# Convolution taps that read the projection's sum in PSUM, a third sum buffer, and the state product ahead of the output projection

### What does this kernel compute?

```python
u = _layernorm(x, ln_w, ln_b)
zxbcdt = u @ in_proj_w.T
xBC = zxbcdt[..., D_INNER:D_INNER + CONV_DIM]
xc = jnp.pad(xBC.transpose(0, 2, 1), ((0, 0), (0, 0), (D_CONV - 1, 0)))
xc = jax.lax.conv_general_dilated(xc, conv_w[:, None, :], (1,), 'VALID', feature_group_count=CONV_DIM, ...)
xBC = jax.nn.silu(xc.transpose(0, 2, 1) + conv_b)
...                                  # scan over tokens with decay dA: y
y = y * jax.nn.silu(z)
y = y * jax.lax.rsqrt(jnp.mean(y * y, -1, keepdims=True) + EPS) * gamma
return x + y @ out_proj_w.T
```

### Which lines change?

ScalarE no longer copies the sum to SBUF. It writes the last tap, with a bias that carries all constants, straight from PSUM into the sum buffer `cv`, of which there are three; VectorE adds the other three taps from PSUM, each to the columns where its shifted source lies in this block. What the first three columns lack is added by a small operation of 3 columns, from a table that is made once for all ten tiles of a block (`edge`). The PSUM bank is given back after the last of these taps. The constants of that table are made once at the start. The scheduler's durations follow; taps 1 to 3 are no longer in `SHARED`, its look-ahead goes from 6 to 4, and in TensorE's line the state product stands before the output projection of the chunk before.

```diff
-AHEAD, AHEAD_M = 12, 6
+AHEAD, AHEAD_M = 12, 4
-SHARED = {"DVE": {"tap1", "tap2", "tap3", "low", "low_v", "null_arg", "null_split", "y_low"},
+SHARED = {"DVE": {"low", "low_v", "null_arg", "null_split", "y_low"},
...
-            add("PE", 2.6, step, [("turn", a, CK - 1), ("slice_low", PIECE_OF[b])], [("single", [("raw", a, b)])])
+            add("PE", 2.6, step, [("turn", a, CK - 1), ("slice_low", PIECE_OF[b])], [("single", [("tap2", a, b)])])
...
-            add("ACT", 1.1, ("raw", i, ct), [("conv", i, ct), before, raw_before, ("logits_out", i), ("bias_get", PIECE_OF[ct])])
-            add("DVE", 0.42, ("tap0", i, ct), [("raw", i, ct), before] if before else [("raw", i, ct)])
-            for t in range(1, TAPS):
-                add("DVE", 0.75, (f"tap{t}", i, ct), [(f"tap{t - 1}", i, ct)])
+            add("ACT", 0.72 if i % 2 else 0.92, ("tap3", i, ct), [("conv", i, ct), before, ("bias_get", PIECE_OF[ct])] + ([] if i % 2 else [last(("edge", i - 1))]))
+            add("DVE", 0.78, ("tap0", i, ct), [("tap3", i, ct)] + ([("edge", i)] if i % 2 else []))
+            for t in (1, 2):
+                add("DVE", 0.69, (f"tap{t}", i, ct), [(f"tap{t - 1}", i, ct)])
...
+            if not last and not ends(ch):
+                yield ("state", ch)
+                yield 1.72
             if ch:
                 yield ("proj", ch - 1)
...
-            if not last and not ends(ch):
-                yield ("state", ch)
-                yield 1.72
             yield ("intra", ch)
...
+            def edge_(i):
+                q.wait_ge(S.halo, NCT * (i // 2 + 1))
+                q.wait_ge(S.cv0, 2 * NCT * (i - 1))
+                for e_, k, n in ((edge, 0, 3), (edge1, 1, 2), (edge2, 2, 1)):
+                    ve.tensor_tensor(e_[:, :, 0:n], halo[:, :, 3 - n:], taps[:, :, k:k + 1].to_broadcast([P, NCT, n]), ALU.mult).then_inc(*own.up())
+                q.wait_ge(*own.now())
+                ve.tensor_tensor(edge[:, :, 0:2], edge[:, :, 0:2], edge1[:, :, 0:2], ALU.add).then_inc(*own.up())
+                q.wait_ge(*own.now())
+                ve.tensor_tensor(edge[:, :, 0], edge[:, :, 0], edge2[:, :, 0], ALU.add).then_inc(S.edge, 1)
             def tap0(i, ct):
...
-                ve.tensor_scalar(c_[:], r_[:, 0:BLK], taps[:, ct, 0:1], conv_bias[:, ct:ct + 1], ALU.mult, ALU.add).then_inc(S.cv0, 1)
+                ve.tensor_tensor(c_[:, 0:3], c_[:, 0:3], (edge if i % 2 else edge_first)[:, ct, 0:3], ALU.add).then_inc(S.cv0, 1)
+                ve.scalar_tensor_tensor(c_[:, 3:], ps[:, 0:BLK - 3], taps[:, ct, 0:1], c_[:, 3:], ALU.mult, ALU.add).then_inc(S.cv0, 1)
+            def tap1(i, ct):
...
+                ve.scalar_tensor_tensor(c_[:, 2:], ps[:, 0:BLK - 2], taps[:, ct, 1:2], c_[:, 2:], ALU.mult, ALU.add).then_inc(S.cv1, 1)
+            def tap2(i, ct):
...
+                ve.scalar_tensor_tensor(c_[:, 1:], ps[:, 0:BLK - 1], taps[:, ct, 2:3], c_[:, 1:], ALU.mult, ALU.add).then_inc(S.conv, 1)
...
-                ac.activation(r_[:, TAPS - 1:], bank("conv", i, ct)[:], ACT.Identity, bias=raw_bias[:, ct:ct + 1],
-                              scale=1.0 / WS).then_inc(S.raw, 1)
...
-                ac.copy(r_[:, 0:TAPS - 1], halo[:, ct, :]).then_inc(*own.up())
...
-                ac.copy(halo[:, ct, :], r_[:, BLK:]).then_inc(S.halo, 1)
+                if i % 2 == 0:
+                    q.wait_ge(S.edge, i // 2)
+                    ac.copy(halo[:, ct, :], ps[:, BLK - (TAPS - 1):]).then_inc(S.halo, 1)
+                ac.activation(cv[t % 3][:], ps[:], ACT.Identity, bias=conv_bias[:, ct:ct + 1], scale=taps[:, ct, 3:4]).then_inc(S.cv3, 1)
```

More of the change, by code:

```diff
@@ L541, in arrange_steps @@
         add("SP", 0.5, ("skip_store", i), [("skip", i, c) for c in range(CK)], extra=11.4)
-        add("DVE", 0.8, ("logits_out", i), [("logits", i), ("bias_get", 0)] + ([("cum_copy", i - 1), ("raw", i - 1, CONVS[-1])] if i else []))
+        add("DVE", 0.8, ("logits_out", i), [("logits", i), ("bias_get", 0)] + ([("cum_copy", i - 1)] if i else []))
         add("DVE", 0.23, ("dt_arg", i), [("logits_out", i)])
@@ L549, in arrange_steps @@
         add("SP", 0.5, ("cum_store", i), [("cum_exp", i)], extra=2.2)
+        if i % 2:
+            add("DVE", 0.7, ("edge", i), [("tap3", i - 1, CONVS[-1])])
         for k, ct in enumerate(CONVS):
-            before = conv_of(i, k - 2) if k > 1 else conv_of(i - 1, NCT - 2 + k) if i else None
-            raw_before = ("raw", i, CONVS[k - 1]) if k else ("raw", i - 1, CONVS[-1]) if i else None
-            add("ACT", 1.1, ("raw", i, ct), [("conv", i, ct), before, raw_before, ("logits_out", i), ("bias_get", PIECE_OF[ct])])
-            add("DVE", 0.42, ("tap0", i, ct), [("raw", i, ct), before] if before else [("raw", i, ct)])
-            for t in range(1, TAPS):
-                add("DVE", 0.75, (f"tap{t}", i, ct), [(f"tap{t - 1}", i, ct)])
-            add("ACT", 0.62, ("conv_silu", i, ct), [(f"tap{TAPS - 1}", i, ct)] + [last((name, CK * (i - 1) - 1)) for name in ("inter", "dxs")])
+            before = conv_of(i, k - 3) if k > 2 else conv_of(i - 1, NCT - 3 + k) if i else None
+            add("ACT", 0.72 if i % 2 else 0.92, ("tap3", i, ct), [("conv", i, ct), before, ("bias_get", PIECE_OF[ct])] + ([] if i % 2 else [last(("edge", i - 1))]))
+            add("DVE", 0.78, ("tap0", i, ct), [("tap3", i, ct)] + ([("edge", i)] if i % 2 else []))
+            for t in (1, 2):
+                add("DVE", 0.69, (f"tap{t}", i, ct), [(f"tap{t - 1}", i, ct)])
+            add("ACT", 0.62, ("conv_silu", i, ct), [("tap2", i, ct)] + [last((name, CK * (i - 1) - 1)) for name in ("inter", "dxs")])
     for ch in range(NCH):
@@ L584, in arrange_steps @@
         else:
-            add("SP", 0.8, ("ecb_in", ch), [("cum_store", i), ("slice_low", len(PIECES) - 1), last(("y_in", ch - 2 if opens(ch - 1) else ch - 1))], extra=ECB_LANDS)
+            add("SP", 0.8, ("ecb_in", ch), [("cum_store", i), ("slice_low", len(PIECES) - 1), ("slice_bias", len(PIECES) - 1), last(("y_in", ch - 2 if opens(ch - 1) else ch - 1))], extra=ECB_LANDS)
             add("ACT", 1.05, ("ecb", ch), [("ecb_in", ch)])
@@ L789, in back @@
                 yield 0.35
-            if not last and not ends(ch):
-                yield ("state", ch)
-                yield 1.72
             yield ("intra", ch)
             yield 1.95
+            if not last and (ch + 1) % CK:
+                yield ("gram", ch + 1)
+                yield 0.22
             if not last:
[L796 to L801, removed]
+                yield ("z", ch + 1, 0)
+                yield 2.96
+                yield ("z", ch + 1, 1)
+                yield 2.96
     plan.append(("x_in", 0))
@@ L912, in __init__ @@
         self.lg_mm, self.lg, self.sct, self.score = (sem(s) for s in ("lg_mm", "lg", "score_tanh", "score"))
[L913 to L916, removed]
+        self.ex0, self.ex1, self.da, self.edge = (sem(s) for s in ("ex_arg", "ex", "dt_a", "edge_sums"))
+        self.conv_mm, self.cv3, self.halo, self.cv0, self.conv = (
+            sem(s) for s in ("conv_mm", "tap3", "halo", "tap0", "conv"))
+        self.cv1 = sem("tap1")
         self.xs = sem("xs")
@@ L1014, in program @@
             cumT = sb(mam, "cumT", [CK * NH, BLK], F32)[:, 0:P]
-            raw = sb2(mam, "raw", [P, BLK + TAPS - 1], F32)
+            cv2 = sb(mam, "cv2", [P, BLK + TAPS - 1], F32)
+            edges = sb(mam, "edges", [P, BLK + TAPS + 1], F32)
             halo = sb(mam, "halo", [P, NCT, TAPS - 1], F32)
-            cv = sb2(mam, "cv", [P, BLK], F32)
+            cv = [*sb2(mam, "cv", [P, BLK], F32), cv2[:, 0:BLK]]
+            tap_sum, edge_first, edge, edge1, edge2 = (
+                edges[:, NCT * TAPS * j:NCT * TAPS * (j + 1)].rearrange("p (c t) -> p c t", t=TAPS) for j in range(5))
             xsT = sb2(mam, "xsT", [P, NCT, BLK], F32)
@@ L1138, in program @@
             "logits": lambda i: [(S.lg, i + 1)],
-            "conv": lambda i, ct: [(S.raw, NCT * i + CONVS.index(ct) + 1)],
+            "conv": lambda i, ct: [(S.conv, NCT * i + CONVS.index(ct) + 1)],
             "cum": lambda i: [(S.cum, i + 1), (S.cumT, i + 1)],
@@ L1511, in prep @@
                 ve.tensor_scalar(a_neg[:], a_neg[:], -1.0, None, ALU.mult)
+                ve.tensor_scalar(taps[:], taps[:], 1.0 / WS, None, ALU.mult).then_inc(*own.up())
+                q.wait_ge(*own.now())
+                ve.tensor_copy(tap_sum[:, :, 0], taps[:, :, 0]).then_inc(*own.up())
+                for t in range(1, TAPS):
+                    q.wait_ge(*own.now())
+                    ve.tensor_tensor(tap_sum[:, :, t], tap_sum[:, :, t - 1], taps[:, :, t], ALU.add).then_inc(*own.up())
+                q.wait_ge(*own.now())
                 ve.tensor_scalar(lw64[:], lw[:], WS, None, ALU.mult)
@@ L1542, in bias_get @@
                         ve.tensor_tensor(dt_b[:], dt_b[:], bk[:, NH:2 * NH], ALU.add)
-                    ve.tensor_copy(raw_bias[:, t0_:t1_], bk[:, 0:t1_ - t0_]).then_inc(S.rb, 1)
+                    for t in range(TAPS - 1):
```

(57 more changed lines are left out.)

### What did one profiled run look like?

One profiled execution on the slowest core, in us unless ns is written; L12 is line 12 of the kernel. 1 busy time (PEld: TensorE's weight loads), 2 busy tenths in 40 slices (PEclk: granted clock), 3 DMA queues, 4 the chain that ended last, 5 costly groups with the idle time before them and its releaser, 6 DMA issues.

```text
span 3604.9 us, 75659 instructions
## 1 busy us (share of the span) xinstructions
PE 3263.5 (91%) x29938; PEld 2084.6 (58%) x29938; DVE 2904.2 (81%) x4998; ACT 2467.4 (68%) x4442; POOL 2175.0 (60%) x1611
## 2 busy tenths in 40 slices
PE   4889999899999989999857999999999999999997
PEld 3556666666666666666634555555555555555554
DVE  5898899899988989999968678777777777777764
ACT  3778767688776868777736665666666676666664
POOL 1555655446655545664657878877656765666665
PEclk9999999999999999999978999999999999999999
DMA  4344434354434443333347668778766876776664
GB/s 138 106 109 110 106 83 109 101 124 110 116 80 115 103 116 101 99 99 101 96 88 161 113 118 132 122 131 159 129 123 122 147 139 127 121 136 123 122 114 66
DMA packets 614290, 415.97 MB, mean 115 GB/s; under 512 B 436167, under 2 KB 530759, under 8 KB 603696
## 3 DMA queue, kind: packets, MB, share of 16 engines
q1 hardware_dynamic: 557616, 308.38, 38.0%
q0 software_dynamic: 56320, 102.75, 16.4%
HBM read 205.35 MB, written 101.71 MB: 85 GB/s over the span
## 4 chain that ended last, share of the span: by engine, by line
PE 36%; DVE 7%; POOL 4%; issue 4%; DMA 4%; ACT 3%; SPq 0%; DVEq 0%; POOLq 0%; ACTq 0%
PE pair L1380 9%; PE pair L1489 7%; PE pair L1396 4%; PE pair L1411 3%; PE pair L1457 2%; PE pair L1458 2%; PE pair L1427 2%; ACT pf L2157 1%; DMA gat<-rows,slot_i 1%; PE pair L1475 1%; PE pair L1477 1%; PE pair L1476 1%; PE pair L1473 1%; DMA oT<-ohl 1%; PE pair L1326 1%
## 5 line engine op out<-in xcount | busy, mean ns | idle before, releaser
L1636 DVE SCALAR_TENSOR_TENSOR cv<-raw,taps,cv 128x512 f32<-128x512 f32 x480 | 477.7, 1021 | 2.7
L1247 PE MATMUL pair<-xhT,whi 128*128 128x512 f16 x1280 | 387.2, 385 | 22.5 <-DVE yb L1710 7.4
L1886 DVE TENSOR_REDUCE smx<-pair 128x2 f32<-128x514 f32 x512 | 349.3, 685 | 68.9 <-PE pair L1427 68.6
L2312 POOL TENSOR_TENSOR ph<-pf,ph 128x1024 f16<-128x1024 f32 x128 | 292.8, 2287 | 179.2 <-ACT ph L2163 178.8
L1295 PE MATMUL pair<-xhT,zhi 128*128 128x128 f16 x4096 | 383.9, 221 | 14.5 <-DVE z_bias L1547 4.6
L1295 PE MATMUL pair<-xhT,zlo 128*128 128x128 f16 x2048 | 374.6, 221 | 0.0
L1326 PE MATMUL pair<-ohi,ghl 128*128 128x512 f16 x1024 | 322.4, 387 | 28.2 <-DVE ghl L1725 8.2
L1295 PEld LDWEIGHTS pair<-xhT,zhi 128*128 128x128 f16 x4096 | 318.9, 99 | 30.6 <-issue 14.9
L2157 ACT ACTIVATE pf<-pair 128x1024 f32<-128x1024 f32 x256 | 261.9, 1023 | 97.2 <-PE pair L1458 85.0
L2053 ACT ACTIVATE de<-de,cum 128x128 f32<-128x128 f32 x1024 | 309.3, 388 | 0.6
L2317 POOL TENSOR_TENSOR ohl<-of,ohl 128x256 f16<-128x256 f32 x256 | 216.5, 851 | 103.2 <-ACT ohl L2170 101.7
(11 more groups left out here) (270 smaller groups left out, 10524.5 us busy)
## 6 DMA issues: line engine op xcount, KB each, us to landing
de<-cum SPq DMA_DIRECT2D x64, 1024.0 KB, 4.8
ecb<-cum SPq DMA_DIRECT2D x112, 256.0 KB, 4.3
rows<-rowt SPq DMA_DIRECT2D x16, 1040.0 KB, 5.7
xin<-x SPq DMA_DIRECT2D x16, 1024.0 KB, 8.5
y<-xin SPq DMA_DIRECT2D x16, 1024.0 KB, 5.7
y<-ob POOLq DMA_DIRECT2D x64, 256.0 KB, 4.2
qb<-qa SPq DMA_DIRECT2D x32, 512.0 KB, 4.5
rbc<-rank SPq DMA_DIRECT2D x63, 256.0 KB
```

The lines of the kernel that those rows point to most:

```text
L1247: ins = pe.matmul(bk[:], w[:, k, ws], xt[:, ha, k, :], start=n == 0, stop=n == 3 * KD - 1)
L1636: ve.scalar_tensor_tensor(c_[:], r_[:, t:t + BLK], taps[:, ct, t:t + 1], c_[:], ALU.mult, ALU.add).then_inc(done, 1)
L1886: ve.tensor_reduce(smx[:, qt, 2 * h2:2 * h2 + 2], sc[:, :, 0:NK + 1], AX.X, ALU.max)
L2312: po.tensor_tensor(p_[:, 1], f[:], p_[:, 0], ALU.subtract).then_inc(S.plp, 1)
```

### How fast was the old version?

| what | value |
|---|---|
| time, median of 3 runs | 3616.61 us (3610.46 to 3623.16) |
| the profiled execution: its own time, its span | 3606.22 us, 3604.9 us |
| TensorE (PE) busy | 3263.5 us, 91% |
| VectorE (DVE) busy | 2904.2 us, 81% |
| ScalarE (ACT) busy | 2467.4 us, 68% |
| GpSimd (POOL) busy | 2175.0 us, 60% |
| granted TensorE clock, mean | 0.974 |

### What did the forecast say?

The prediction took VectorE as the limit of the Mamba half, with TensorE's idle time of about 160 us capping the gain. Half won, some 80 us, and nothing in attention: 3616.6 - 80 = 3535 us, range 3470 to 3595.

### Faster or slower?

The kernel now needs 2.8% less time.

The kernel after takes 3511.43 us in the median of four runs (3508.32 to 3519.76), against 3614.62 us before (now with four runs): a ratio of 0.9715 with a 95% interval of 0.969 to 0.974, 103 us less. The profiled execution after took 3512.51 us with a span of 3511.2 us.

The account below looks back on a forecast made before the run.

Parts of the forecast that it names:

- half of TensorE's idle time would be won: Mamba half: of TensorE's idle time of about 160 us, half was expected to be won, some 80 us.
- 160 us of idle time in the Mamba half: TensorE's idle time over the Mamba half, from 23 us in 300 and 39 in the last 250: about 160 us.
- the attention half gains nothing: Attention half: no gain was expected there.
- The taps were held up, and would not be in PSUM: Convolution taps on VectorE: median 0.75 us, longest 4.2 from SBUF; from PSUM 0.65 to 0.7 us without hold-ups.
- The tile costs VectorE 2.4 us, saving 260 us: Convolution tile on VectorE: 4.1 us falls to 0.4 + 3 x 0.68 = 2.4; 160 tiles save about 260 us.
- lose a copy or two per tile: ScalarE in the convolution: a copy or two fewer per tile, said not to be on the path.
- VectorE taken as the limit: Mamba half: TensorE waits mostly for results in VectorE's list; VectorE busy 277 of 300 us, then 239 of 250.
- The way to the other side: Mamba blocks: banks held 2 to 3 us longer, state product reordered; 2 us in 16 blocks, about 3650 us; slower 0.09.

### Why was the prediction right, and where it was not?

Main cause of the measured 103 us: two parts, and with either of them taken back more than half of it is gone. VectorE's taps read PSUM and are no longer held up (0.74 us each, never over 0.753, where the taps on the SBUF copy averaged 1.02 and reached 4.2 us), and a third sum buffer lets the scheduler write an order in which TensorE waits less. With the taps from PSUM and two buffers the kernel took 0.990 of the time before; with three buffers and the taps on data in SBUF, 0.987 to 0.991; with both, 0.9712 and 0.9715 in two different orders. Taking either one back from the whole costs 60 to 78 us (0.016 to 0.020 of the time before). What the rest of the change, ScalarE writing the last tap in VectorE's place, is worth without both parts was not tried, so it is not shown that each part alone would win nothing. The scheduling edits (look-ahead, shared steps, place of the state product) added nothing: without them the change gave 0.9712, and alone, in the kernel before, they cost 2.5%.

- **Direction and size.** The forecast was 3535 us, 80 us less; 103 us came, inside the range of 3470 to 3595. That it came so near is partly luck: that half of TensorE's idle time would be won was a guess, and with what the forecast reasoned about, taps from PSUM, but with two buffers, the kernel won only about 30 us. It had counted 160 us of idle time in the Mamba half and no shorter matmuls. TensorE's idle time there fell from 199 to 129 us, and its busy time for nearly the same matmuls from 1624 to 1602 us, at a granted clock of 0.98 before and 0.99 after. That the attention half gains nothing was right (1782 us before, 1780 after).
- **The taps were held up, and would not be in PSUM.** This held. With the same lists, waits and banks and only the source of the taps put into SBUF, the medians stayed at 0.74 to 0.75 us and the means rose to 0.98 to 1.14; the kernel took 65 us more. The hold-ups go with GpSimd: put together from the timelines, 137 of the 480 taps over the SBUF copy took longer than 0.8 us, and each of these overlapped an elementwise operation of GpSimd, as 23% of the others did; in the kernel after 63% of the taps overlap one, and none is held up. The Trainium skill, "SBUF — State Buffer", Who interferes with whom, says that a VectorE instruction with at most one SBUF input outside the two-port modes does not contend with GpSimd, and that one with two SBUF inputs contends with a GpSimd instruction that reads SBUF. The trace agrees: taps from PSUM end by 0.753 us, and the three-column addend with two SBUF inputs, 0.158 us in the median, reaches 2.3 us.
- **The tile costs VectorE 2.4 us, saving 260 us.** The term was too good (and by its own figures, 4.1 less 2.4 us, it would have been 270). Over the whole span a tile went from 0.89 + 3 x 1.02 = 3.95 us to 0.38 + 0.738 + 0.741 + 0.744 = 2.60 us, so 160 tiles save 216 us: a tap is 0.74 us, not 0.68, and the old mean was read from the middle of the Mamba half, where it was higher. VectorE's busy time up to the end of the search fell by less, from 1614 to 1460 us, because the table for the first columns takes some 20 us and other operations with two SBUF operands took longer in the new order: the mask product went from 2.51 to 2.77 us and the skip term from 1.23 to 1.58. It is not shown that the hold-ups moved to them from the taps: with the taps from PSUM and the scheduling edits put back they took 2.57 and 1.27 us, and with the taps on other data in SBUF in the new order 2.57 and 1.55. ScalarE was to lose a copy or two per tile; its busy time up to the end of the search stayed at 1348 and 1345 us.
- **VectorE taken as the limit.** This is the step that failed. The prediction let the gain follow from VectorE's saved time, with TensorE's idle time as the bound. With taps from PSUM and two buffers VectorE was busy 929 of 1200 us, less than in the full change (1021), and the kernel won 1% only. VectorE's time counted where the third buffer was there: then putting the taps back on SBUF cost 60 to 65 us. What the prediction left out is the third sum buffer. A sum is in use from ScalarE's first write to the end of SiLU; put together from the timelines of the 160 tiles, that is 14.4 us on average in the kernel after, while a tile comes every 9.9 us. With two buffers both were taken for about 755 us of the Mamba half; with three, a third was taken for about 130 us, and for about 400 us with the scheduling edits put back. When the scheduler was told of two buffers while three were there, the kernel took 3572 us, as with two (3579), where only the order of the lists differs from the kernel of 3511: the third buffer's gain sits in the order that each engine's list fixes beforehand. That in such an order TensorE waits less is seen (49 us idle of 1200 against 70); which single exchange in the lists brings it was not tried.
- **The way to the other side.** The prediction feared that banks held longer, together with the new order of the state product, would make TensorE wait more. A new order can cost that much: with the scheduling edits alone, and the taps still on the SBUF copy, the kernel took 3698 us. In the whole change they cost nothing measurable, and from 400 to 1600 us TensorE's matmuls waited 8.7 us in all for a last tap, so the longer hold of the banks cost little.

### What carries over to other kernels?

Where a profile shows an operation's median far below its mean, look at what holds it up before counting its work: another operand's place can free it. What the freed time is worth is a second question, as it brought about 1% here while the sum buffers were two. In a kernel whose lists are fixed beforehand, a buffer counts by the order that the scheduler may write with it, so a faster stage and the buffer that lets others run ahead of it have to be judged together; here the change was worth about 1% with either taken back and 2.9% with both. Edits of an order should be timed against the kernel that they end up in, since the same three edits cost 2.5% in one and nothing in another.

### What did the runs show of the hardware?

- A tap of 509 to 511 columns takes the same time with one operand in PSUM (medians 0.736 to 0.749 us) as with both in SBUF when nothing holds it up (medians 0.741 to 0.751). The Trainium skill, "VectorE: DVE Perf Modes", The TRN2 errata, gives a larger fixed cost for a PSUM source (120 cycles) than for SBUF (58). The trace does not agree for this operation, and the measurement decides.
- An Identity activation of 128x512 from PSUM takes ScalarE 0.78 us with a scale for each partition, where it took 0.67 us with a constant scale and another tile to write to.
- GpSimd's busy time up to the end of the search fell as well, from 962 to 887 us. Two of its 1024-column operations went from 2.36 to 2.15 us and from 2.59 to 2.45, a third rose from 2.22 to 2.33.
